# Splitting the adjacency buffers of a graph layer into landing slots and transposed units

**Profiler page.** One profiled execution on the slowest core, in us unless ns is written; L12 is line 12 of the kernel. 1 busy time (PEld: TensorE's weight loads), 2 busy tenths in 40 slices (PEclk: granted clock), 3 DMA queues, 4 the chain that ended last, 5 costly groups with the idle time before them and its releaser, 6 DMA issues.

```text
span 1221.1 us, 12440 instructions
## 1 busy us (share of the span) xinstructions
PE 984.9 (81%) x3328; PEld 652.6 (53%) x3328; DVE 986.4 (81%) x1317; ACT 604.0 (49%) x1149; POOL 724.7 (59%) x310
## 2 busy tenths in 40 slices
PE   5446597998879978996899978996889978987880
PEld 4424354764556645663566546663566546654560
DVE  4899996789788888599868989589877989699804
ACT  5765434363626463455616463354626463454525
POOL 0042767685667747585748756686748756685710
PEclk9667998999889988999889988898889988997985
DMA  9997999999999999999999999899999999999300
GB/s 194 214 182 144 200 236 307 203 265 278 274 243 251 287 253 270 191 288 255 296 193 256 291 253 266 175 289 256 303 194 246 290 252 272 227 289 250 81 0 17
DMA packets 283905, 281.87 MB, mean 231 GB/s; under 512 B 8784, under 2 KB 279760, under 8 KB 283856
## 3 DMA queue, kind: packets, MB, share of 16 engines
q1 hardware_dynamic: 151008, 145.77, 51.8%
q10 hardware_dynamic: 132848, 135.61, 46.7%
HBM read 277.15 MB, written 4.19 MB: 230 GB/s over the span
## 4 chain that ended last, share of the span: by engine, by line
DVE 32%; issue 22%; DMA 13%; POOL 13%; PE 13%; ACT 6%; SPq 1%; ACTq 1%; POOLq 0%; DVEq 0%
POOL a_low L819 13%; DMA a_in<-adj 12%; DVE a_in L317 12%; PE psum L846 4%; PE psum L861 2%; DVE y_rows L526 2%; DVE L_exact L462 2%; PE psum L863 2%; PE psum L862 2%; DVE a_low L325 2%; PE psum L913 2%; ACT y_rows L764 2%; DVE side L524 2%; ACT v_sqT L645 1%; DVE pair_numbers L343 1%
## 5 line engine op out<-in xcount | busy, mean ns | idle before, releaser
L819 POOL TENSOR_TENSOR a_low<-a_in,a_high 128x1024 fp32r<-128x1024 f32 x304 | 724.0, 2414 | 448.5 <-ACT a_high L617 448.5
L317 DVE STREAM_TRANSPOSE a_in<-a_in 128x2048 f32<-128x2048 f32 x256 | 572.3, 2283 | 133.7 <-DMA a_in<-adj 133.2
L861 PE MATMUL psum<-a_high,L_high 128*128 128x512 f32 x640 | 310.6, 485 | 180.0 <-POOL a_low L819 115.3
L617 ACT ACTIVATE a_high<-a_in 128x1024 fp32r<-128x1024 f32 x320 | 323.7, 1052 | 251.0 <-PE psum L863 190.2
L846 PE MATMUL psum<-a_in,L_whole 128*128 128x512 f32 x768 | 351.2, 602 | 0.0
L862 PE MATMUL psum<-a_low,L_high 128*128 128x512 f32 x640 | 278.2, 435 | 0.0
L863 PE MATMUL psum<-a_high,L_low 128*128 128x512 f32 x640 | 278.1, 435 | 0.0
L861 PEld LDWEIGHTS psum<-a_high,L_high 128*128 128x128 f32 x640 | 134.3, 210 | 267.7 <-POOL a_low L819 123.2
L846 PEld LDWEIGHTS psum<-a_in,L_whole 128*128 128x128 f32 x768 | 147.1, 194 | 152.5 <-issue 145.7
L862 PEld LDWEIGHTS psum<-a_low,L_high 128*128 128x128 f32 x640 | 135.9, 212 | 37.7 <-issue 10.8
L863 PEld LDWEIGHTS psum<-a_high,L_low 128*128 128x128 f32 x640 | 134.7, 210 | 36.2
(11 more groups left out here) (149 smaller groups left out, 704.6 us busy)
## 6 DMA issues: line engine op xcount, KB each, us to landing
a_in<-adj SPq DMA_DIRECT2D x270, 512.0 KB, 12.5
a_in<-adj ACTq DMA_DIRECT2D x242, 512.0 KB, 10.6
x_all<-x SPq DMA_DIRECT2D x16, 256.0 KB, 6.2
x_rows<-x ACTq DMA_DIRECT2D x8, 512.0 KB, 10.2
out<-y_rows ACTq DMA_DIRECT2D x8, 512.0 KB, 5.7
w_embed<-embed ACTq DMA_DIRECT2D x1, 64.0 KB, 3.0
b_embed<-embed_bias ACTq DMA_DIRECT2D x1, 64.0 KB, 5.3
b_layer<-layer_bias ACTq DMA_DIRECT2D x1, 64.0 KB, 6.3
```

Of the source, the lines that this page charges most:

```text
L317: v.transpose(unit, unit).then_inc(unit_turned, 1)
L617: a.activation(a_high[:, high], a_in[place(j, w)[0]][:, :, cols], ACT.Copy)\
L819: g.tensor_tensor(a_low[slot][:, :, cols], a_in[slot][:, :, cols], a_high[:, high].bitcast(F32), ALU.subtract)\
L861: t_e.matmul(bank, L_high[:, tile, :], high, start=first, stop=False)
```

**Old kernel.**

| | before |
|---|---|
| median of 3 runs | 1223.65 us (1223.48 to 1227.71) |
| the profiled execution: its time / its span | 1222.95 us / 1221.1 us |
| TensorE busy | 984.9 us, 81% |
| VectorE busy | 986.4 us, 81% |
| ScalarE busy | 604.0 us, 49% |
| GpSimd busy | 724.7 us, 59% |
| mean granted TensorE clock | 0.893 |
| moved by DMA | 281.87 MB, mean 231 GB/s |

**Task.**

```python
# x: 8192 x 128, adj: 8192 x 8192, embed: 128 x 128, layer: 256 x 128, all float32
h = h_mul(x, embed)                       # exp_map_zero(log_map_zero(x) @ embed)
h = h_add(h, embed_bias[None, :])
neigh = exp_map_zero(adj @ log_map_zero(h))           # 8192 x 8192 times 8192 x 128
out = h_mul(jnp.concatenate((x, neigh), axis=1), layer)
out = h_add(out, layer_bias[None, :])
return _layernorm(x + out, axis=-1)
```

**Change tried.** There are now four landing slots of 16 KB a partition, used in turn, and six slots of 8 KB for transposed units; together they take what the seven slots took. VectorE transposes a unit from its landing slot into a transposed slot, where the four 32-row squares of a tile lie so that each tile is one run of 512 elements. A landing slot is refilled when VectorE has transposed both of its units. VectorE waits, before it writes a transposed slot, until TensorE has multiplied the unit that lay there, five to seven units earlier. a_high and a_low have the new order too. ScalarE's refills stand right behind its copy of the slot's last unit; they stood four units behind it.

```diff
-SLOT_OF_STEP = (0, 1, 2, 3, 4, 0, 5, 6, 3, 1, 0, 2, 4, 3, 5, 6)
-IN_SLOTS = 7
...
-REFILL_BEHIND = 4
-REFILLS = [(2 * EARLIER_USE[s] + 1 + REFILL_BEHIND, s) for s in range(PAIR_STEPS)]
+IN_SLOTS = 4
+USES_OF_IN_SLOT = PAIR_STEPS // IN_SLOTS
+REFILLS = [(2 * (s - IN_SLOTS) + 1, s) for s in range(PAIR_STEPS)]
...
+TURNED_SLOTS = 6
+SLOT_OF_UNIT = (0, 1, 2, 3, 4, 5, 0, 1, 2, 3, 4, 5, 0, 1, 2, 3, 4, 5, 0, 2, 1, 4, 3, 5, 2, 0, 4, 1, 3, 2, 5, 4)
...
-            a_low.append(over(f"a_low_{i}", [P, GROUPS, STEP_COLS], F32R, next_place()))
-            a_in.append(sb(f"a_in_{i}", [P, GROUPS, STEP_COLS]))
-        a_high = sb("a_high", [P, H_SLOTS, GROUPS, HALF_COLS], F32R)
+            a_low.append(over(f"a_low_{i}", [P, UNIT_TILES, ROWS], F32R, next_place()))
+            a_turned.append(sb(f"a_turned_{i}", [P, UNIT_TILES, ROWS]))
+        a_high = sb("a_high", [P, H_SLOTS, HALF, ROWS], F32R)
...
-                    wait(sp, half_multiplied, HALVES * (2 * PERIOD * m + 2 * last + 2))
+                    wait(sp, unit_turned, 2 * PERIOD * m + 2 * (s - IN_SLOTS) + 2)
...
-                unit = a_in[slot][:, :, at:at + UNIT_COLS]
-                v.transpose(unit, unit).then_inc(unit_turned, 1)
+                to = turned_slot(j, w)
+                earlier = EARLIER_UNIT[PERIOD * j + w]
...
+                    dve.wait_ge(half_multiplied, HALVES * (2 * PERIOD * m + earlier + 1))
+                v.transpose(a_turned[to][:, :, :].rearrange("p i (g c) -> p g i c", c=R),
+                            a_in[slot][:, :, at:at + UNIT_COLS].rearrange("p g (i c) -> p g i c", c=R))\
+                    .then_inc(unit_turned, 1)
...
-                act.wait_ge(half_multiplied, HALVES * (2 * PERIOD * m + 2 * earlier + 2))
+                act.wait_ge(unit_turned, 2 * PERIOD * m + 2 * (s - IN_SLOTS) + 2)
...
-                                                  a_in[slot][:, :, at + R * i:at + R * (i + 1)],
+                                                  a_turned[slot][:, i, :],
...
-                                    low = a_low[slot][:, :, cols.start + R * i:cols.start + R * (i + 1)]
-                                    high = a_high[:, high_slot, :, R * i:R * (i + 1)]
+                                    low = a_low[slot][:, HALF * e + i, :]
+                                    high = a_high[:, high_slot, i, :]
```

More of the change, by code:

```diff
@@ L33 @@
 WHOLE = [w for w in range(PERIOD) if KINDS[w] == "M"]
-SLOT_OF_STEP = (0, 1, 2, 3, 4, 0, 5, 6, 3, 1, 0, 2, 4, 3, 5, 6)
-IN_SLOTS = 7
-STEPS_OF_SLOT = [[s for s in range(2 * STEPS) if SLOT_OF_STEP[s] == slot] for slot in range(IN_SLOTS)]
 PAIR_STEPS = 2 * STEPS
-EARLIER_USE = [max(t for t in range(s - PAIR_STEPS, s) if SLOT_OF_STEP[t % PAIR_STEPS] == SLOT_OF_STEP[s])
-               for s in range(PAIR_STEPS)]
-REFILL_BEHIND = 4
-REFILLS = [(2 * EARLIER_USE[s] + 1 + REFILL_BEHIND, s) for s in range(PAIR_STEPS)]
+IN_SLOTS = 4
+USES_OF_IN_SLOT = PAIR_STEPS // IN_SLOTS
+REFILLS = [(2 * (s - IN_SLOTS) + 1, s) for s in range(PAIR_STEPS)]
 QUADS_OF_SP = (0, 1)
 QUADS_OF_ACT = (2, 3)
+TURNED_SLOTS = 6
+SLOT_OF_UNIT = (0, 1, 2, 3, 4, 5, 0, 1, 2, 3, 4, 5, 0, 1, 2, 3, 4, 5, 0, 2, 1, 4, 3, 5, 2, 0, 4, 1, 3, 2, 5, 4)
+EARLIER_UNIT = [max(t for t in range(u - 2 * PERIOD, u) if SLOT_OF_UNIT[t % (2 * PERIOD)] == SLOT_OF_UNIT[u])
+                for u in range(2 * PERIOD)]
 HALVES = 2
 HALF = UNIT_TILES // HALVES
-HALF_COLS = HALF * R
 H_SLOTS = 5
@@ L54 @@
 X_PARTS = 4
-X_SLOTS = (IN_SLOTS - 2, IN_SLOTS)
+X_SLOTS = (TURNED_SLOTS - 4, TURNED_SLOTS)
 DMA = 16
@@ L122, in next_place @@
             return (nc.sbuf_base + 31) // 32 * 32
-        a_in, a_low = [], []
-        for i in range(IN_SLOTS):
+        a_in = [sb(f"a_in_{i}", [P, GROUPS, STEP_COLS]) for i in range(IN_SLOTS)]
+        a_turned, a_low = [], []
+        for i in range(TURNED_SLOTS):
             if i == X_SLOTS[0]:
                 x_all = over("x_all", [P, ALL_TILES, D], F32, next_place())
-            a_low.append(over(f"a_low_{i}", [P, GROUPS, STEP_COLS], F32R, next_place()))
-            a_in.append(sb(f"a_in_{i}", [P, GROUPS, STEP_COLS]))
-        a_high = sb("a_high", [P, H_SLOTS, GROUPS, HALF_COLS], F32R)
+            a_low.append(over(f"a_low_{i}", [P, UNIT_TILES, ROWS], F32R, next_place()))
+            a_turned.append(sb(f"a_turned_{i}", [P, UNIT_TILES, ROWS]))
+        a_high = sb("a_high", [P, H_SLOTS, HALF, ROWS], F32R)
         L_high = sb("L_high", [P, len(SPLIT) * UNIT_TILES, D], F32R)
@@ L213, in place, with turned_slot @@
         def place(j, w):
-            return SLOT_OF_STEP[STEPS * j + w // 2], UNIT_COLS * (w % 2)
+            return (STEPS * j + w // 2) % IN_SLOTS, UNIT_COLS * (w % 2)
+        def turned_slot(j, w):
+            return SLOT_OF_UNIT[PERIOD * j + w]
         def halves_of(j, w):
-            at = UNIT_COLS * (w % 2)
             for e in range(HALVES):
                 n = HALVES * (len(SPLIT) * j + ORDER[w]) + e
-                yield e, n, slice(at + HALF_COLS * e, at + HALF_COLS * (e + 1)), n % H_SLOTS
+                yield e, n, slice(HALF * e, HALF * (e + 1)), n % H_SLOTS
         def low_made(m, j, w, e):
@@ L286, in blocks @@
             def blocks(m, hooks):
[L287 to L292, removed]
-                    wait(sp, half_multiplied, HALVES * (2 * PERIOD * m + 2 * last + 2))
[L294 to L297, removed]
+                for s in range(PAIR_STEPS):
+                    slot = s % IN_SLOTS
+                    wait(sp, unit_turned, 2 * PERIOD * m + 2 * (s - IN_SLOTS) + 2)
+                    filled_first = isinstance(m, int) and m == 0 and s < IN_SLOTS
                     for q in range(QUADS) if filled_first else QUADS_OF_SP:
@@ L311, in turn @@
                 slot, at = place(j, w)
-                users = STEPS_OF_SLOT[slot]
-                uses = len(users) * m + users.index(STEPS * j + w // 2) + 1
+                uses = USES_OF_IN_SLOT * m + (STEPS * j + w // 2) // IN_SLOTS + 1
                 dve.wait_ge(step_landed[slot], QUADS * DMA * uses)
-                unit = a_in[slot][:, :, at:at + UNIT_COLS]
-                v.transpose(unit, unit).then_inc(unit_turned, 1)
+                to = turned_slot(j, w)
+                earlier = EARLIER_UNIT[PERIOD * j + w]
+                if isinstance(m, int) and m == 0 and earlier < 0:
+                    if to in range(*X_SLOTS):
+                        dve.wait_ge(L_s["x_turned"], PERIOD)
+                        dve.wait_ge(L_s["x_squared"], PERIOD)
+                else:
+                    dve.wait_ge(half_multiplied, HALVES * (2 * PERIOD * m + earlier + 1))
+                v.transpose(a_turned[to][:, :, :].rearrange("p i (g c) -> p g i c", c=R),
+                            a_in[slot][:, :, at:at + UNIT_COLS].rearrange("p g (i c) -> p g i c", c=R))\
+                    .then_inc(unit_turned, 1)
             def low(m, at):
                 j, w = divmod(at, PERIOD)
-                slot = place(j, w)[0]
-                for _, n, cols, high in halves_of(j, w):
+                slot = turned_slot(j, w)
+                for _, n, tiles, high in halves_of(j, w):
                     dve.wait_ge(high_made, HALVES * 2 * len(SPLIT) * m + n + 1)
-                    v.tensor_tensor(a_low[slot][:, :, cols], a_in[slot][:, :, cols], a_high[:, high].bitcast(F32),
-                                    ALU.subtract).then_inc(low_by_vector, 1)
+                    v.tensor_tensor(a_low[slot][:, tiles, :], a_turned[slot][:, tiles, :],
+                                    a_high[:, high].bitcast(F32), ALU.subtract).then_inc(low_by_vector, 1)
             def blocks(m, hooks):
@@ L592, in refill @@
             def refill(m, s):
-                slot, earlier = SLOT_OF_STEP[s], EARLIER_USE[s]
-                act.wait_ge(half_multiplied, HALVES * (2 * PERIOD * m + 2 * earlier + 2))
+                slot = s % IN_SLOTS
+                act.wait_ge(unit_turned, 2 * PERIOD * m + 2 * (s - IN_SLOTS) + 2)
                 for q in QUADS_OF_ACT:
@@ L602, in refills @@
                 for place_of, s in REFILLS:
-                    if place_of == at and not (isinstance(m, int) and m == 0 and EARLIER_USE[s] < 0):
+                    if place_of == at:
                         refill(m, s)
@@ L613, in blocks @@
                             act.wait_ge(unit_turned, PERIOD * b + w + 1)
-                            for _, n, cols, high in halves_of(j, w):
+                            for _, n, tiles, high in halves_of(j, w):
                                 wait(act, half_multiplied, high_free(m, n))
-                                a.activation(a_high[:, high], a_in[place(j, w)[0]][:, :, cols], ACT.Copy)\
+                                a.activation(a_high[:, high], a_turned[turned_slot(j, w)][:, tiles, :], ACT.Copy)\
                                     .then_inc(high_made, 1)
@@ L814, in blocks @@
                         if KINDS[w] == "S" and PERIOD * j + w not in LOW_BY_VECTOR:
-                            slot = place(j, w)[0]
```

(11 more changed lines are left out.)

**Predicted.** No engine was taken as full between front and tail; VectorE was nearest to a bound, its busy time and transfer waits filling 92% of the span. The sum was 1224 - 38 + 4 = 1190 us, range 1150 to 1232 us.

**Outcome.** The kernel now needs 2.9% more time.

The changed kernel takes 1261.64 us (median of 4 runs, 1254.81 to 1265.26) against 1225.45 us before in the same comparison: a ratio of 1.0288, 95% interval 1.0235 to 1.0342. It is slower by 36 us. The profiled execution took 1259.11 us, with a span of 1257.3 us.

A forecast was written before the change was run, and what follows sets the result against it.

The forecast's parts named there:

- VectorE's 133.2 us of waits for transfers: VectorE's 29 waits over the span, nearly all expected to go once refills start when VectorE has left the slot.
- 38 us of gain: Time off at the end of the kernel: 27 us from ScalarE's waits plus 11 us from TensorE's.
- half of ScalarE's 54.6 us of waits for transposes: ScalarE's waits for a transpose; half of them, 27 us, was expected to come off the time.
- a tenth of TensorE's 115.3 us of waits for a_low: TensorE's waits for a_low; a tenth of them, 11 us, was expected to come off the time.
- the new wait for TensorE: VectorE waiting when five to seven units ahead, some 25 us; mostly harmless, some 4 us lost over bursts of small work.
- the transpose's length: VectorE's transpose, 2283 ns, moves as many elements as before and should keep its length.
- The rival it named for a slower kernel: VectorE's scattering transpose 10% longer, 228 ns on 256, 58 us, giving 1245 us; chance of slower 0.17.
- The tail: End of the kernel, where TensorE works off about 14 units after the last transfer; expected to stay.
- four steps, 34 us, enough: Refills start four steps ahead, some 34 us at 8.5 us a step, so nearly all transfer waits should go.

**Why the prediction was wrong.**

The prediction was 1190 us, faster by 35 us; the kernel became slower by 36 us (1261.64 against 1225.45 us, ratio 1.0288).

- **Main cause.** The changed kernel lets VectorE transpose a unit only when TensorE has multiplied the unit that lay in the slot, five to seven units earlier. That wait alone, added to the kernel before with its seven slots, its order in memory and its refills, gave 1264.41 against 1225.07 us, ratio 1.0318. The same wait set eight units back gave 1222.1 against 1223.92 us, ratio 0.9994. Such a lead is too short for this kernel, and eight units are enough. In the kernel before, VectorE was 5 to 9 units ahead in the first ten units of a pair (6.8 on average); in the changed kernel it was 4 or 5.
- **Transfers: right in the trace, wrong in worth.** The prediction said that VectorE's 133.2 us of waits for transfers would nearly all go. They fell to 8.4 us. It then took 38 us of gain from this: half of ScalarE's 54.6 us of waits for transposes, which came out at 62.2 us, and a tenth of TensorE's 115.3 us of waits for a_low, which came out at 167.6 us. Neither fell. With the lead held to eight units VectorE still waited 106.1 us for transfers, and the time was that of the kernel before; with the lead held to five to seven it waited 44.9 us, and the kernel was 39 us slower (1264.41 against 1225.07 us). So those waits don't measure what transfers cost. No run took them away and left the lead as it was, so what they were worth in the kernel before stays open. With the short lead, refills asked for earlier were worth something in the first pair: the wait alone lost 10.8 us ahead of the first clamped sums (VectorE's small work on row sums, once in each pair) and the changed kernel 1.2 us, with 11.6 and 1 us of VectorE's waits for transfers there, against 21.6 us before.
- **The failed step.** The prediction said of the new wait for TensorE, at five to seven units or some 25 us, that "most of it is harmless back pressure" and gave 4 us for it. It measured 138.1 + 37.6 = 175.7 us in VectorE's waits and, as the run with the wait alone shows, 39 us of time. A unit takes 135.3 / 32 = 4.2 us, so six are indeed some 25 us. But the limit is met just where VectorE used to be further ahead, and the engines aren't level: VectorE has long row work in between, and ScalarE stands at fixed places for results that VectorE makes several units later. Behind unit 4 of a pair ScalarE waits for the clamped sums, which VectorE makes behind unit 7. Before, that wait was 0.69 us in the pair looked at; after it was 9.23 us, since VectorE had to wait 4.30 and 4.73 us for slots on the way to unit 7. Over the span it went from 16.5 to 65.4 us.
- **How it reaches the end.** While ScalarE waits it makes no a_high, GpSimd then no a_low, and TensorE's wait for a_low grew from 115.3 to 167.6 us; the time TensorE isn't busy grew by 42.8 us and its busy time fell by 6.6 us, which makes the 36.2 us of the span. The Trainium skill ("TensorE: Matmul & The Clock Gate", section "Architectural detail: the array is 16× 32×32, not 1× 128×128") states that ScalarE's and VectorE's queues are strict first in, first out; the trace agrees, with ScalarE idle for 9.23 us at the row work while no later copy goes ahead of it. Moving VectorE's first row work one to two units forward brought only 6 us by the medians (1255.23 us), and four such moves 14 us (1247.7 us), with waits for transposes in place of what went (115.5 us, 62.2 in the changed kernel). How the 36 us divide among these ways stays open.
- **Where it lies along the span.** From one pair's clamped sums to the next, four of the seven periods lost 37.7 us together (582.7 against 545.0 us) and the other three gained 2.7 us. In these four ScalarE's loop jumps back, and its sequencer stood 8.2 to 8.4 us behind each jump before, 10.6 to 16.1 us after. With the wait alone the gaps were 8.1 to 8.3 us, and the four periods lost 25.6 us; with the lead held to eight units they were 8.2 to 8.4 us and nothing was lost. So the longer lead bridges the standstill, as far as the places in the traces tell; no run takes the jump out, and whether the changed kernel's longer gaps cost it the further 12 us of these periods isn't shown.
- **The transpose into another buffer.** The prediction kept the transpose's length, and it did stay: 2283 ns before, 2290 ns after. The rival it named for a slower kernel, a transpose longer by 10%, didn't come about; the kernel was slower for another reason. With the old order of elements the changed kernel took 1260.68 us, ratio 1.0286, so the order is worth nothing in time.
- **The tail.** It was expected to stay, and with the seven periods between the first and the last clamped sums making 35.0 of the 36.2 us, the front and the end are indeed nearly as before. The prediction counted about 14 units that TensorE works off after the last transfer; the trace before has nine (the last transfer ends at 1140.1 us, TensorE's last unit at 1181.6 us). Nothing in its sum hangs on this.
- **The order of slots.** The prediction gave the lead only as a number of units for the transfers (four steps, 34 us, enough). It did not ask how far ahead VectorE had been before. Seven slots shared by both uses let the free room go where it was needed, a lead of up to nine units early in a pair and of one to four in its middle; the split fixes six units of it for the lead. Dividing the same memory as three landing slots and eight units took 1328.43 us, with 300.7 us of VectorE's waits for transfers, so there was no better fixed division among the two that were tried.

**What to carry to other kernels.**

When one pool of buffers is split in two, count from the old trace how far each engine ran ahead of the next, place by place, and compare that with the new fixed limit, in units and not in average microseconds. A little of the largest lead could be spared here (nine units before, seven with the wait eight back), but not half of it. Look at periods one by one before taking their mean: here four of seven carried the loss. A bare limit can be tried before the whole change is built: add the wait alone to the old kernel, at two distances. And a wait of an engine for its input, however long, isn't a gain to be had if that engine is only filling its lead; look for what the engine behind it waits for.

**What the runs showed of the hardware.**

The tile as one run of 512 elements instead of 16 runs of 32 made the float32r multiplies a little shorter: 426 ns on average against 432 ns in the changed kernel with the old order, and 435 ns in the kernel before. The shortest of them took 387 ns in every kernel with the new order and 397 ns in every kernel with the old. Over the three multiplies of a tile TensorE was busy 307.0 + 272.8 + 271.8 = 851.6 us in the changed kernel and 310.9 + 276.4 + 276.5 = 863.8 us in the same kernel with the old order. No run shows this in the kernel's time. The edit changes the shape in which the output is written along with that of the operand, so the two aren't told apart. The Trainium skill ("SBUF — State Buffer", section "Door 1: The DMA port swizzle (why `[64,N]` ≈ `[32,N]`)") states that this memory has lines of 16 bytes, that consecutive accesses to one line have full bandwidth, and that each access that crosses to a new line pays a penalty. A run of 32 float32 fills eight such lines, so both orders cross lines equally often, and by that the two would be equal. The measured difference is 6 ns in 432, and the measurement decides.

ScalarE's sequencer showed nothing for 8.1 to 8.4 us behind every jump back to the start of its loop, in the kernel before, with the wait alone and with the wait eight units back alike (four jumps each); the one pass through the same branch that doesn't jump left a gap of 0.2 to 0.4 us in these kernels. The profile puts such a gap down to another engine's semaphore in some places (TensorE's, for 8.56 us) and to nothing in others.
